# A routed feed-forward stage whose token rows are gathered by a token table instead of scattered first

## What was changed

The zero store of `xg` in the first attention stage goes, and `xg` with it. The router's weights and constants are loaded and split in the load phase, behind the input. In the last stage SyncE stores the token rows once to `rows`; VectorE makes one-hot tables, TensorE multiplies them into a table of token numbers for every tile, and GpSimd gathers each tile of `xg` from `rows` by an indirect DMA, four buffers deep. The return rows get 24 buffers of their own in the freed weight slots 4 and 0, and two rounds of their sums stand elsewhere.

```diff
-def phase_load(c):
+def phase_load(c, route):
 ...
             for t in range(NT):
                 sp.dma_start(c.X[:, t, :], c.inp["x"][t * P:(t + 1) * P, :]).then_inc(x_in[t], 16)
+            route.load(sp)
 ...
                 norm.dve_step(dve, t)
+            route.split(dve)
 ...
+    def name_tokens(self, pe):
+        out = self.c.PS[:, self.BANK, self.IDS:self.IDS + TILES]
+        pe.wait_ge(self.here_done, 1)
+        for i in range(3):
+            pe.wait_ge(self.row_done, i + 1)
+            for t in range(NT):
+                n = i * NT + t
+                last = pe.matmul(out, self.row[:, n, :], self.here[:, n, :], start=(n == 0), stop=(n == 3 * NT - 1),
+                                 skip_group_check=True)
+        last.then_inc(self.named, 1)
 ...
         link(v.tensor_reduce(self.at32[:], self.picked[:], AX.X, ALU.add))
+        link(v.tensor_copy(self.ati[:], flat3))
+        v.tensor_scalar(self.tilei[:], self.ati[:], 7, None, ALU.logical_shift_right)
+        link(v.tensor_scalar(self.lowi[:], self.ati[:], P - 1, None, ALU.bitwise_and))
+        v.tensor_copy(self.tile[:], self.tilei[:])
+        link(v.tensor_copy(self.low[:], self.lowi[:]))
 ...
+        between()
+        link(v.tensor_tensor(self.here32[:], wide(self.tile[:], TILES), tiles, ALU.is_equal))
+        token = self.of.before32[:, P:P + NT].unsqueeze(1).unsqueeze(3).broadcast_to([P, 3, NT, TILES])
+        by = lambda a: a[:].rearrange("p (c t) j -> p c t j", c=3)
+        v.tensor_tensor(by(self.here), by(self.here32), token, ALU.mult).then_inc(self.here_done, 1)
+        for i in range(3):
+            some = slice(i * NT, (i + 1) * NT)
+            cells = self.small[:, 48:48 + P].unsqueeze(1).broadcast_to([P, NT, P])
+            v.tensor_tensor(self.row[:, some, :], wide(self.low[:, some], P), cells, ALU.is_equal).then_inc(self.row_done, 1)
+        self.tables(dve, row, column, one, link)
+
+    def name(self, dve):
+        v, bank = self.c.nc.vector, self.c.PS[:, self.BANK, :]
+        dve.wait_ge(self.named, 1)
+        v.tensor_copy(self.tokens[:], bank[:, self.IDS:self.IDS + TILES]).then_inc(self.tokens_done, 1)
         v.tensor_copy(self.at[:], self.at32[:]).then_inc(self.placed, 1)
 ...
-            route.load(sp)
             for n in range(LOADS):
+                if n == 2:
+                    sp.dma_start(c.rows.rearrange("(t p) d -> p t d", p=P), c.X[:]).then_inc(rows_stored, 16)
 ...
+            pool.wait_ge(rows_stored, 16)
+            pool.wait_ge(route.tokens_done, 1)
+            for j in range(TILES):
+                need(pool, x_turned, j - XR + 1)
+                nc.gpsimd.indirect_dma_start(xg[:, j % XR, :], None, c.rows[:],
+                                             bass.IndirectOffsetOnAxis(ap=route.tokens[:, j:j + 1], axis=0)
+                                             ).then_inc(x_in[j % XR], 16)
             pool.wait_ge(route.placed, 1)
-            for t in range(NT):
-                for i in range(3):
-                    nc.gpsimd.indirect_dma_start(c.xg[:], bass.IndirectOffsetOnAxis(ap=route.at[:, i, t:t + 1], axis=0),
-                                                 c.X[:, t, :], None).then_inc(scattered[t // QT], 16)
-            pool.wait_ge(w_ready, LOADS)
 ...
                 for t in range(NT):
-                    n = NT * i + t
-                    need(pool, added, QT + n - YB + 1)
-                    nc.gpsimd.indirect_dma_start(yb[:, n % YB, :], None, c.yg[:],
+                    nc.gpsimd.indirect_dma_start(yb[NT * i + t], None, c.yg[:],
 ...
             shared_up(0, 0, 0)
+            route.counts(pe)
             shared_up(0, 1, 0)
-            route.counts(pe)
             shared_up(0, 2, 0)
             shared_up(0, 3, 0)
+            route.name_tokens(pe)
 ...
-            route.split(dve)
             split_lo(0)
             split_lo(1)
             route.select(dve)
+            route.place(dve, lambda: (g(0, 1), shared_low(0, 0)))
             split_lo(2)
-            g(0, 1)
-            shared_low(0, 0)
-            route.place(dve)
             for m in range(1, KD):
                 g(m, 2 * (m % 2) + 1)
                 shared_low(0, m)
+            route.name(dve)
             route.weigh(dve)
 ...
             for m in range(KD):
                 g(before_shared(KD + m), 2 * (m % 2) + 1)
                 shared_low(1, m)
-                if m in (1, 2):
-                    for t in range(NT):
-                        add_choice(m, t)
+                for t in range(QT * m, QT * (m + 1) if m < 2 else 0):
+                    add_choice(1, t)
+            for t in range(NT):
+                add_choice(2, t)
 ...
-            for rows in (c.xg, c.yg):
-                sp.dma_start(rows.rearrange("(j p) d -> p j d", p=P),
-                             zero[:].unsqueeze(1).broadcast_to([P, TILES, D])).then_inc(rows_cleared, 16)
+            sp.dma_start(c.yg.rearrange("(j p) d -> p j d", p=P),
+                         zero[:].unsqueeze(1).broadcast_to([P, TILES, D])).then_inc(rows_cleared, 16)
```

More of the change, by code:

```diff
@@ L103, in __init__ @@
         self.ctxT = [nc.dram_tensor(f"ctxT_{n}", [B, D, S2], F16, kind="Internal").ap() for n in ("hi", "lo")]
-        self.xg, self.yg = (nc.dram_tensor(n, [TILES * P, D], F32, kind="Internal").ap() for n in ("xg", "yg"))
+        self.rows = nc.dram_tensor("rows", [B * S, D], F32, kind="Internal").ap()
+        self.yg = nc.dram_tensor("yg", [TILES * P, D], F32, kind="Internal").ap()
     def sb(self, ctx, name, shape, dt):
@@ L388, in choose, with __init__, load, split @@
         nc.vector.tensor_tensor(W[:, :, 0:routed], E[:, :, 0:routed], over_e(m, routed), ALU.mult).then_inc(self.chosen, 1)
+class RouterInput:
+    def __init__(self, c, ctx, wg, bias, selection):
+        self.c, self.wg, self.bias, self.selection = c, wg, bias, selection
+        n = NE - 1
+        sb = lambda name, shape, dt=F32: c.sb(ctx, name, shape, dt)
+        self.w32, self.wh, self.wl = sb("route_w32", [P, KD, n]), sb("route_wh", [P, KD, n], F16), sb("route_wl", [P, KD, n], F16)
+        self.bb, self.sel_b = sb("route_bias", [P, n]), sb("route_selection", [P, n])
+        self.below, self.small = sb("route_below", [P, 8, 8]), sb("small", [P, 48 + P])
+        self.before32, self.before, self.ones = sb("before32", [P, P + NT]), sb("before", [P, P], BF16), sb("ones", [P, P], BF16)
+        self.arrived = ctx.enter_context(c.nc.semaphore("route_arrived"))
+        self.parts = ctx.enter_context(c.nc.semaphore("route_parts"))
+    def load(self, sp):
+        c = self.c
+        sp.dma_start(self.w32[:], self.wg.rearrange("(k p) n -> p k n", p=P)).then_inc(self.arrived, 16)
+        sp.dma_start(self.bb[:], self.bias.partition_broadcast(P)).then_inc(self.arrived, 16)
+        sp.dma_start(self.sel_b[:], self.selection.partition_broadcast(P)).then_inc(self.arrived, 16)
+        sp.dma_start(self.below[:], c.inp["c_below"].partition_broadcast(P)).then_inc(self.arrived, 16)
+        sp.dma_start(self.small[:], c.inp["c_small"].partition_broadcast(P)).then_inc(self.arrived, 16)
+        sp.dma_start(self.before32[:], c.inp["c_before"]).then_inc(self.arrived, 16)
+    def split(self, dve):
+        nc = self.c.nc
+        dve.wait_ge(self.arrived, 96)
+        nc.vector.tensor_scalar(self.wh[:], self.w32[:], WS, None, ALU.mult).then_inc(self.parts, 1)
+        dve.wait_ge(self.parts, 1)
+        nc.vector.scalar_tensor_tensor(out=self.wl[:], in0=self.w32[:], scalar=WS, in1=self.wh[:],
+                                       op0=ALU.mult, op1=ALU.subtract).then_inc(self.parts, 1)
+        nc.vector.tensor_copy(self.before[:], self.before32[:, 0:P]).then_inc(self.parts, 1)
+        nc.vector.memset(self.ones[:], 1.0).then_inc(self.parts, 1)
 class Router:
@@ L399, with __init__ @@
     COUNT = 128
+    IDS = 160
     Q = NE - 1
-    def __init__(self, c, ctx, W, wg, bias, selection):
-        self.c, self.W, self.wg, self.bias, self.selection = c, W, wg, bias, selection
+    def __init__(self, c, ctx, of, scratch):
+        self.c, self.of = c, of
+        self.wh, self.wl, self.bb, self.sel_b, self.below = of.wh, of.wl, of.bb, of.sel_b, of.below
+        self.small, self.before, self.ones = of.small, of.before, of.ones
         n = self.Q
@@ L406, in __init__ @@
         sem = lambda name: c.sem(ctx, name)
[L407 to L410, removed]
         self.gT = sb("gT", [n, B, S])
         self.G, self.K, self.E = sb("G", [P, NT, n]), sb("keys", [P, NT, n]), sb("E", [P, NT, n])
-        self.gt, self.eq = sb("gt", [P, NT, n, n]), sb("eq", [P, NT, n, n])
         self.rank, self.sel, self.sel16 = sb("rank", [P, NT, n]), sb("sel", [P, NT, n]), sb("sel16", [P, NT, n], BF16)
@@ L416, in __init__, with take @@
         self.n, self.ce, self.pos7, self.base = sb("n", [P, n]), sb("ce", [P, n]), sb("pos7", [P, n]), sb("base", [P, n])
-        self.ft, self.first, self.eq7, self.bt = sb("ft", [P, n, 8]), sb("first", [P, n, n]), sb("eq7", [P, n, n]), sb("bt", [P, n, n])
```

(94 more changed lines are left out.)

## The computation

```python
def _expert_ffn(x, w1, wg, w2):
    return jax.nn.silu(x @ w1) * (x @ wg) @ w2
output = _expert_ffn(x, Ws1, Wsg, Ws2)                      # shared expert, every token
gate_probas = jax.nn.softmax(x @ gate_w + gate_b, axis=-1)  # 7 experts
_, topk_idxs = jax.lax.top_k(gate_probas + biases, 3)
topk_probas = jnp.take_along_axis(gate_probas, topk_idxs, axis=-1)
topk_probas = topk_probas / jnp.sum(topk_probas, axis=-1, keepdims=True)
for e in range(7):
    w_e = jnp.sum(topk_probas * (topk_idxs == e), axis=-1)
    output = output + _expert_ffn(x, W1[e], Wg[e], W2[e]) * w_e[..., None]
x = _layernorm(x + output, axis=-1)
```

## Where the time went without the edit

| what | value |
|---|---|
| median of 3 runs | 2382.0 us (2381.21 to 2384.54) |
| profiled execution | 2377.95 us, span 2376.2 us |
| busy: PE, DVE, ACT, POOL | 86%, 64%, 45%, 22% |
| DMA in the first of 40 slices (59.4 us each) | 8 tenths busy, 323 GB/s |
| zero stores in that slice | `xg` and `yg`, 7680 KB each |
| last stage, from its first DMA issue to the end | 1981 to 2376 us |

### Its profile

One profiled execution on the slowest core, in us unless ns is written; L12 is line 12 of the kernel. 1 busy time (PEld: TensorE's weight loads), 2 busy tenths in 40 slices (PEclk: granted clock), 3 DMA queues, 4 the chain that ended last, 5 costly groups with the idle time before them and its releaser, 6 DMA issues. The chain is left out here.

```text
span 2376.2 us, 34190 instructions
## 1 busy us (share of the span) xinstructions
PE 2035.3 (86%) x11304; PEld 1208.4 (51%) x11304; DVE 1521.2 (64%) x2859; ACT 1058.3 (45%) x2238; POOL 523.8 (22%) x456
## 2 busy tenths in 40 slices
PE   6678887797899989995999999996698886599997
PEld 3344444344677757773454545453255543255553
DVE  4566667646677567765775848477699965344336
ACT  2344444323233323332553627273688893244331
POOL 1223221002233123330010101011545450400003
PEclk8799999798899979998999999998599997799998
DMA  8100000301111021102201110001800001555424
GB/s 323 65 24 23 0 1 1 111 36 53 38 44 44 0 68 45 44 22 78 59 30 36 37 36 18 1 1 37 197 1 1 1 1 56 208 186 186 134 76 151
DMA packets 106040, 147.05 MB, mean 62 GB/s; under 512 B 9694, under 2 KB 53022, under 8 KB 105902
## 3 DMA queue, kind: packets, MB, share of 16 engines
q1 hardware_dynamic: 93422, 116.96, 16.0%
q10 hardware_dynamic: 8640, 15.73, 1.9%
q0 software_dynamic: 3840, 12.59, 1.6%
HBM read 105.87 MB, written 36.18 MB: 60 GB/s over the span
## 5 line engine op out<-in xcount | busy, mean ns | idle before, releaser
L1076 POOL TENSOR_TENSOR wl<-stage,wh 128x512 fp32r<-128x512 f32 x80 | 117.3, 1496 | 394.4 <-DVE wh L1067 394.4
L1176 ACT ACTIVATE h<-PS,bup 128x512 f32<-128x512 f32 x64 | 44.1, 689 | 277.8 <-PE PS L79 277.8
L77 PE MATMUL PS<-XTh,wh 128*128 128x512 f16 x416 | 162.9, 392 | 1.8 <-DVE wl L2028 1.3
L78 PE MATMUL PS<-XTl,wh 128*128 128x512 f16 x416 | 162.4, 390 | 0.0
L79 PE MATMUL PS<-XTh,wl 128*128 128x512 f16 x416 | 161.6, 388 | 0.0
L1335 POOL TENSOR_TENSOR Zl<-z,Zh 128x512 f16<-128x512 f32 x32 | 51.1, 1598 | 492.9 <-ACT Zh L1496 492.9
L2631 ACT ACTIVATE P<-PS 128x512 f32<-128x512 f32 (+3 forms) x256 | 135.4, 529 | 22.7 <-PE PS L2557 19.8
L2460 POOL TENSOR_TENSOR PTl<-P,PTh 128x512 f16<-128x512 f32 (+2 forms) x128 | 116.3, 918 | 125.6 <-ACT PTh L2632 125.5
L2632 ACT ACTIVATE PTh<-PS 128x512 f16<-128x512 f32 (+3 forms) x256 | 136.5, 533 | 0.0
L2647 DVE TENSOR_REDUCE M<-PS 128x1 f32<-128x640 f32 (+3 forms) x128 | 127.1, 1013 | 4.3 <-PE PS L2533 4.3
L2460 DVE TENSOR_TENSOR PTl<-P,PTh 128x512 f16<-128x512 f32 (+1 forms) x128 | 96.1, 756 | 48.3 <-ACT PTh L2632 47.1
(11 more groups left out here) (370 smaller groups left out, 5956.2 us busy)
## 6 DMA issues: line engine op xcount, KB each, us to landing
stage<-in_ffn_W SPq DMA_DIRECT2D x18, 1024.0 KB
stage<-in_ffn_Wg SPq DMA_DIRECT2D x9, 1024.0 KB
stage<-in_ffn_Wup SPq DMA_DIRECT2D x16, 512.0 KB, 3.9
stage<-in_ffn_Wdn SPq DMA_DIRECT2D x16, 512.0 KB, 3.6
xg<-zero SPq DMA_DIRECT2D x1, 7680.0 KB
yg<-zero SPq DMA_DIRECT2D x1, 7680.0 KB
xg<-xg ACTq DMA_DIRECT2D x30, 256.0 KB, 2.8
yg<-yo ACTq DMA_DIRECT2D x30, 256.0 KB
```

The lines of the kernel that those rows point to most:

```text
L77: pe.matmul(out, a[0], b[0], start=start, stop=False, skip_group_check=True)
L78: pe.matmul(out, a[0], b[1], start=False, stop=False, skip_group_check=True)
L1076: nc.gpsimd.tensor_tensor(piece(wl[q], ch), piece(st, ch), plain(piece(wh[q], ch)), ALU.subtract).then_inc(w_lo, 1)
```

## A guess before measuring

TensorE was taken to bound most of the last stage, its thirty tiles unchanged, so only waits could move. Terms 16.5 + 7 + 2 - 2 = 23.5 us gave about 2359 us, range 2349 to 2369 us.

## Timing with the edit

Run time went down by 1.3%.

The changed kernel takes 2349.45 us (median of 4 runs, 2348.21 to 2353.8) against 2381.61 us before (4 runs, 2381.08 to 2384.54): ratio 0.9866, 95% interval 0.9849 to 0.9883. That is 32.2 us less.

The account below looks back on a forecast made before the run.

Parts of the forecast that it names:

- first attention stage, to the third group's weights: First attention stage: VectorE's and TensorE's wait for the second group's key weights behind both zero stores goes whole, 16.5 us gained.
- start of the last stage, to the third turn: Last stage's start: the 7.5 us TensorE wait for the first tile behind 24 scatters goes, counted as 7 us.
- from there to the last normalization: Last stage's end: about 7 us earlier, 5.4 us longer, so 2 us gained, which gather contention may take back.
- load phase, which gets longer: Load phase: the constants behind the input lengthen it by about 2 us.
- The early constants: Last stage's start: the 11.0 us wait for router weights goes, but shared expert weights bound next, so only routing starts earlier.
- The one-hot tables: Last stage's start: tables and their matmuls spend about what the earlier routing saves; the 8.9 us wait for VectorE's sums stays.
- The wait for the first tile: Last stage: TensorE's 7.5 us wait for the first tile behind 24 scatters goes; counted as 7 us.
- the early start: Last stage's end: early return rows cut some waits, about 7 us earlier, against 5.4 us for third-choice sums now last.

## Afterwards

### Why the prediction was right in direction and too small in size

The forecast was 2359 us, 23.5 us faster, within 2349 to 2369 us; measured were 2349.45 us, 32.2 us faster (ratio 0.9866, 0.9849 to 0.9883). The terms of its sum, and what the two profiles show for the same stretches:

| term | forecast | profiles |
|---|---|---|
| first attention stage, to the third group's weights | 16.5 us | 19.4 us |
| start of the last stage, to the third turn (the transposition that opens a token tile) | 7 us | 11.3 us |
| from there to the last normalization | 2 us | 1.3 us |
| load phase, which gets longer | -2 us | -0.1 us |
| sum | 23.5 us | 31.9 us |

That the time still lies in the range, by 0.45 us, is in part luck: the terms were off by 8.4 us together, three of the four on the side of a smaller gain.

**The main cause was called rightly and sized a little low.** The largest part of the gain is in the first attention stage, not in the stage that was rewritten: the key weights of its second group of heads no longer wait behind the zero store that the change removes. They stood on SyncE's queue behind two zero stores of 7.86 MB each; VectorE waited 16.4 us for them and TensorE 16.5 us. With only the removed store put back into the changed kernel it took 2368.15 us, 18.7 us more (21.0 us more when each is taken against the kernel before of its own round); with both stores kept in the old kernel but moved behind the weight loads it took 2361.11 us in place of 2379.32 us. So it was the place of the stores ahead of the loads, not the bytes that they write. The forecast took the wait alone, 16.5 us, and the whole wait did go. It left out two things. Behind the wait TensorE first ran at the low clock: the granted clock was 0.50, its level of 1.2 GHz, in ten idle microseconds and 0.61 in the ten after them, and 1.00 from 60 to 70 us in the changed kernel. About 0.9 us are left for this, once the wait is taken off the time between the second group's weights and the third's (78.7 us before, 61.3 us after). And the work ahead of the wait, the first group, took 29.6 us in place of 31.7 us; with the store put back it took 29.5 us too, but the wait grew to 19.6 us, so only without the store is this gain kept. Why the first group got quicker stays open.

The page "DMA: Bandwidth & Descriptors" of the Trainium skill says, in "Queues, rings and completion order", that each DMA engine consumes descriptors in ring order. The trace agrees: the key weights issued at 45.54 us behind both stores were first used at 69.44 us, those issued at 43.57 us behind one store at 51.02 us. The page "TensorE: Matmul & The Clock Gate" of the Trainium skill says, in "Part 1: The HAM clock gate", that the clock is at 1.2 GHz when the engine has been idle and that activity releases the throttle. The rows at 0.50, 0.61 and 1.00 agree.

**The price of the constants in the load phase, 2 us, was not there.** The next stage's first weight load was issued at 13.50 us after and 13.39 us before. Over all the kernels measured this moment lies between 13.2 and 14.5 us, with early constants and without alike. VectorE waited 0.65 us for the constants behind its own work on the input.

**The early constants did more than start the routing; this step failed.** The forecast said that the shared expert's own weights bound the start of the last stage, so that early constants would only start the routing earlier, for the one-hot tables to spend. In the old kernel with nothing but the constants moved into the load phase, the stage became 6.8 us shorter (392.9 to 386.1 us from the end of its input to the last normalization) and the kernel took 2372.75 us against 2380.86 us. In the changed kernel with the constants moved back, the stage became 7.1 us longer. The shared expert's weights did bound the start, but they themselves stood behind the six loads of constants: with early constants alone their first split on ScalarE began 7.4 us behind the stage's input and not 12.5 us. Their second split, which had also stood behind the copies of the router's logits, began at 10.1 us and not at 17.6 us, and TensorE's first product with these weights at 14.4 us and not at 21.9 us.

**The one-hot tables spent most of that, as the forecast had it.** The longer placing on VectorE, which gives every choice its row and builds the tables (0.90, 0.91 and 3.49 us for the one-hot steps alone, with TensorE waiting up to 5.7 us for a product behind it) puts the last sum of the shared expert's first batch at 73.2 us behind the stage's input. With early constants alone it is at 67.5 us, in the kernel before at 74.5 us. So 6.9 us were saved and 5.7 us spent, where the forecast set the two equal: the balance was nearly right, though what saved the time was not the step that it named.

**The wait for the first tile was worth more than its length.** The forecast counted the 7.5 us in which TensorE waited for the first tile behind the 24 scatters. The wait is gone. Behind it TensorE had run at the low clock: granted 0.50 in the first turn, which took 1.12 us, and 1.00 in the changed kernel, where it took 0.60 us. From the first turn to the second it is 7.4 us in place of 9.7 us, with the same 24 matmuls between them. So the first turn comes 8.9 us earlier (81.9 to 73.0 us) and the third 11.3 us (99.3 to 88.0 us).

**The end: the size was near, the early start was not the reason.** The forecast gave 2 us, about 7 us from early return rows less 5.4 us for the eight sums that now come last. Measured are 1.3 us. The last low part of the shared expert does come 7.3 us earlier, counted from the third turn, and 6.0 us more follow it. With the first two rounds of return gathers held back until the last weights were split, nothing changed (380.4 against 380.3 us). The five waits for return rows of the kernel before, 2.7 us in all, are gone with early and with late gathers, which leaves the 24 buffers in place of the ring of eight and the new place of the sums; no run parts these two.

The runs give nearly the same sum as the profiles: 18.7 us (or 21.0) for the store, 6.8 us for the early constants, and 5.8 us for the table, the gathers and the end (386.1 less 380.3), 31.3 us (or 33.6) of the 32.2 measured. The rest is within the spread of the runs.

### What to carry to other kernels

When a buffer goes, look first for who filled it and on which queue: clearing it can have held back loads of a stage far from the one that is rewritten, and moving the clearing behind the loads gave nearly the same (18.2 us, with both stores moved). A consumer that gets quicker gains nothing while its data come late: the 2 us of a quicker first group were lost as long as the store stood ahead of the weights. To the price of an idle stretch of TensorE belongs the low clock behind it; here it was 0.9 us behind a wait of 16.5 us and 2.3 us behind one of 7.5 us. Small loads that a router needs are worth moving ahead when larger loads stand behind them on the same queue, or when an engine has other work behind the step that uses them.

### What the runs showed that was not expected

The issue of a DMA itself can take long: on SyncE's queue it took 14.69 us for the 256 KB of key weights behind two stores of 7.86 MB each, and 0.40 us behind one. And the two profiled executions of before and after differ by 24.2 us where the medians differ by 32.2 us, by the granted clock of unchanged stages (0.93 against 0.95 in one of 280 us): positions far apart in two single traces did not show what the change is worth; the lengths of single stages add up to 31.9 of the 32.2 us.
